# Products of constants that nobody reads, placed in TensorE's pauses of a two-block transformer kernel

### What does this kernel compute?

```python
# x, ctx: (8, 256, 128) f32; every weight and product is f32
x = x + tanh(g_xattn[0]) * softmax_attention(layernorm(x), ctx)     # 16 heads of 8: the "A" stage, with its front
x = x + tanh(g_ffn[0]) * local_transformer(layernorm(x))            # 2 layers: 8 heads of 64, window 64, then a gated FFN of 341
x = x + tanh(g_xattn[1]) * causal_linear_attention(layernorm(x), ctx)  # 16 heads of 8: "linear"
x = x + tanh(g_ffn[1]) * mixture(layernorm(x))                      # top 8 of 32 experts of 64, and a shared one

def _layer(x, ...):                      # of the local transformer
    q, k, v = split(shift_token(x) @ wqkv, 3)
    q, k = rotary(l2norm(q) * qs), rotary(l2norm(k) * ksc)
    x = x + local_attention(q, k, v) @ wo
    a, g = split(layernorm(shift_token(x)) * lg + lb @ w1 + b1, 2)
    return x + (a * gelu(g)) @ w2 + b2
```

### What does the change do?

A helper issues `n` products of two constant matrices (a 128x128 matrix of 1/128 and 512 columns of the constants) into a bank that nobody reads before it is written anew. It is called at ten places in TensorE's program: after the weights are turned and after the query projection in the front, around the centring of the two residuals, after the second and the third turning in each local layer, before the centring of the second sequence in each local layer, and in the linear attention after the last running sum, where a wait is added as well. In a turn that is 27 products, 23 in the first.

```diff
--- before.py
+++ after.py
@@ -665,6 +665,11 @@
                     for b in range(NB):
                         var_pe(0, b, 3 + 3 * b)
 
+                def kept_awake(n, to):
+
+                    for _ in range(n):
+                        mm(bank[to][:, :], mean, cf[:, 0:512], start=True, stop=True)
+
                 def context(n, to, w):
                     if n >= 2:
                         biased(bank[to][:, :], 128 * (n - 1), 128)
@@ -687,6 +692,7 @@
                     if before:
                         before["fill"](2)
                         before["weights_turned"]()
+                        kept_awake(4, 0)
                     else:
                         pe.wait_ge(s_constants_bf16, 16)
                     pe.wait_ge(s_padded, of(s_padded, 2))
@@ -704,6 +710,7 @@
                                   start=True, stop=True)
                     last.then_inc(s_projected, 1)
                     pe.wait_ge(s_projection_out, of(s_projection_out, 1))
+                    kept_awake(3, 6)
                     for t in range(T):
                         if t >= 2:
                             pe.wait_ge(s_q_stack_out, of(s_q_stack_out, t - 1))
@@ -827,10 +834,12 @@
                     back_A(1)
                     experts(STEPS)
                     result_A(0)
+                    kept_awake(1, 6)
                     centre_pe(xT, 0, 3, s_stream, NB + 1)
                     var_pe(1, 0, 3)
                     if before:
                         before["final_turned"]()
+                    kept_awake(1, 6)
 
                 def project(l, t):
                     pe.wait_ge(s_shifted, of(s_shifted, 2 * NB * l + t // TPB + 1))
@@ -868,8 +877,10 @@
                             if l == 0 and t == TPB:
 
                                 result_A(1)
+                                kept_awake(1, 0)
                                 centre_pe(xT, 1, 1, s_stream, NB + 2)
                                 var_pe(1, 1, 1)
+                                kept_awake(4, 0)
                             project(l, t)
 
                         def turned(m):
@@ -977,6 +988,8 @@
                         for bb in range(NB):
                             for m in ((0, 1, 2, 3), (6, 7))[bb]:
                                 turned(m)
+                                if m in (1, 2):
+                                    kept_awake(1, 0)
                             scores_for_max(bb)
 
                             if bb == 0:
@@ -1028,6 +1041,7 @@
                         hidden(0, 1)
                         output(1)
                         hidden(0, 2)
+                        kept_awake(3, 0)
                         centre_pe(hflat, 1, 1, s_shifted, 2 * NB * l + NB + 2)
                         var_pe(2 + l, 1, 1)
                         contracted(0)
@@ -1065,6 +1079,8 @@
                             last = mm(o, ones, kf[:, t - 1, :], start=False, stop=True)
                     last.then_inc(s_c_k_running, 1)
                     running(3)
+                    pe.wait_ge(s_c_times_q, of(s_c_times_q, 4))
+                    kept_awake(3, 7)
                     for b in range(NB):
                         for t in range(TPB * b, TPB * b + TPB):
                             pe.wait_ge(s_c_quotient, of(s_c_quotient, t + 1))
```

### Where does the old version spend its time?

One profiled execution on the slowest core, in us unless ns is written; L12 is line 12 of the kernel. 1 busy time (PEld: TensorE's weight loads), 2 busy tenths in 40 slices (PEclk: granted clock), 3 DMA queues, 4 the chain that ended last, 5 costly groups with the idle time before them and its releaser, 6 DMA issues.

```text
span 1312.3 us, 17245 instructions
## 1 busy us (share of the span) xinstructions
PE 1045.0 (80%) x6500; PEld 619.3 (47%) x6500; DVE 765.8 (58%) x1569; ACT 545.9 (42%) x1060; POOL 228.1 (17%) x248
## 2 busy tenths in 40 slices
PE   3877878866996888885799688777679878788788
PEld 3444646544342564653444356554434336556332
DVE  3646374365765737446585564745467564663566
ACT  3363454433443455433254436433325344634222
POOL 3013041220001305022000321312100041322100
PEclk9598989885997998987699799898779989998889
DMA  9020000001121000000012000000101200000021
GB/s 244 21 34 1 1 0 1 1 0 35 50 54 36 1 1 0 1 1 20 23 50 53 28 1 0 2 0 0 35 24 51 42 8 1 0 1 1 0 83 56
DMA packets 60866, 31.68 MB, mean 24 GB/s; under 512 B 38189, under 2 KB 51184, under 8 KB 60784
## 3 DMA queue, kind: packets, MB, share of 16 engines
q1 hardware_dynamic: 59684, 30.42, 8.6%
q10 hardware_dynamic: 972, 0.16, 0.1%
q0 software_dynamic: 128, 0.01, 0.0%
HBM read 28.02 MB, written 2.36 MB: 23 GB/s over the span
## 4 chain that ended last, share of the span: by engine, by line
PE 62%; DVE 24%; ACT 8%; issue 4%; DMA 1%; ACTq 0%; POOL 0%; DVEq 0%; SPq 0%
PE bank L843 5%; PE bank L1113 4%; PE bank L941 4%; PE bank L1106 4%; PE bank L1117 3%; PE bank L1012 3%; PE bank L901 3%; PE bank L927 3%; PE bank L766 2%; PE bank L972 2%; PE bank L631 2%; PE bank L723 2%; PE bank L942 2%; PE bank L751 2%; DVE mx L1721 2%
## 5 line engine op out<-in xcount | busy, mean ns | idle before, releaser
L573 POOL TENSOR_TENSOR arena<-arena,rot 128x256 f32<-128x256 f32 x64 | 51.0, 797 | 611.7 <-ACT arena L1309 611.7
L843 PE MATMUL bank<-w_qkv,hT 128*128 128x512 f32 x192 | 104.0, 688 | 24.4 <-DVE hT L1618 21.8
L1912 DVE SCALAR_TENSOR_TENSOR arena<-bank,vcol,wb 128x512 f32<-128x512 f32 x64 | 48.1, 751 | 87.2 <-ACT arena L1434 59.8
L1261 ACT ACTIVATE PT<-bank 128x512 f32<-128x512 f32 x128 | 69.5, 595 | 64.6 <-PE bank L751 64.3
L1592 DVE TENSOR_REDUCE mx<-bank 128x2 f32<-128x512 f32 x128 | 81.9, 684 | 13.4 <-PE bank L723 13.3
L1434 ACT ACTIVATE arena<-bank,vhalf 128x512 f32<-128x512 f32 (+1 forms) x68 | 46.7, 687 | 101.7 <-PE bank L1106 101.6
L1113 PE MATMUL bank<-nT,w_u 128*128 128x512 f32 x128 | 75.4, 673 | 4.5 <-DVE arena L1926 4.5
L1721 DVE TENSOR_REDUCE mx<-bank 128x2 f32<-128x384 f32 (+1 forms) x96 | 53.3, 597 | 41.7 <-PE bank L901 41.7
L1309 ACT ACTIVATE arena<-bank 128x512 f32<-128x512 f32 x64 | 37.9, 593 | 94.1 <-PE bank L843 94.0
L843 PEld LDWEIGHTS bank<-w_qkv,hT 128*128 128x128 f32 x192 | 40.8, 222 | 74.8 <-issue 54.8
L1366 ACT ACTIVATE PT<-bank 128x320 f32<-128x320 f32 x128 | 48.8, 433 | 64.9 <-PE bank L927 64.9
(11 more groups left out here) (229 smaller groups left out, 2226.1 us busy)
## 6 DMA issues: line engine op xcount, KB each, us to landing
wb<-w_dram SPq DMA_DIRECT2D x128, 128.0 KB, 2.9
w_qkv<-in_L_ffn_wqkv SPq DMA_DIRECT2D x2, 768.0 KB
x_tok<-in_x SPq DMA_DIRECT2D x4, 256.0 KB, 3.1
c_tok<-in_ctx SPq DMA_DIRECT2D x4, 256.0 KB, 3.8
order_dram<-att SPq DMA_DIRECT2D x16, 64.0 KB, 4.1
x_tok<-order_dram SPq DMA_DIRECT2D x8, 128.0 KB, 2.1
out<-o_out SPq DMA_DIRECT2D x4, 256.0 KB, 2.3
w<-in_L_ffn_w SPq DMA_DIRECT2D x2, 341.0 KB
```

What stands on the lines that cost most here:

```text
L573: nc.gpsimd.tensor_tensor(qk_s[:, m, :, 0:h2], qk[:, m, :, h2:LD], tab[:, :, 0:h2].to_broadcast([128, LH, h2]), ALU.mult)
L843: mm(bank[proj[n % 6]][:, :], hT[:, :, :].rearrange("p b n -> p (b n)")[:, 128 * t:128 * t + 128], w_qkv[:, l, INNER * part:INNER * part + ...
L1261: A(PT[:, n % 4, :, :].rearrange("p a b -> p (a b)"), bank[5 + n % 2][:, :], ACT.Exp, scale=float(DH) ** -0.5).then_inc(s_a_exp, 1)
```

### What were the times without the change?

| | |
|---|---|
| median of three runs | 1314.02 us (1313.04 to 1314.56) |
| profiled execution, its time | 1314.08 us |
| profiled execution, its span | 1312.3 us, 17245 instructions |
| mean granted TensorE clock | 0.894 |
| TensorE busy | 1045.0 us (80%), 6500 matmuls |
| TensorE weight loads busy | 619.3 us (47%) |
| VectorE busy | 765.8 us (58%) |
| ScalarE busy | 545.9 us (42%) |
| GpSimd busy | 228.1 us (17%) |
| chain that ended last | TensorE 62%, VectorE 24%, ScalarE 8%, issue 4% |

### What was expected?

TensorE was taken as the largest part of the chain of waits (62%), partly at half clock; gains of 16 us less 3.3 and some 4 gave about 8.5 us in each of four turns, 34 us, so 1280 us (1258 to 1304).

### Faster or slower?

Run time went down by 2.2%.

The changed kernel takes 1286.28 us, the median of five runs (1279.74 to 1287.30), against 1314.07 us (1313.04 to 1315.45) before. The ratio is 0.9778, with a 95% interval of 0.9758 to 0.9799: 27.8 us or 2.2% faster. The profiled execution is the quickest of the five, 1279.74 us with a span of 1277.9 us, so the traces differ by 34.4 us where the medians differ by 27.8 us.

A forecast was written before the change was run, and what follows sets the result against it.

The forecast's parts named there:

- a front: Start of a turn, granted 0.50 for a 20 us slice: could return up to half of 15.1 us; counted as 6 us.
- The start of the projection: First residual and its projection: holding the clock there was forecast to gain 2.5 us a turn.
- The stretch behind it: After the 3.94 us pause, where six matmuls take 4.41 us against 2.84 at full clock: forecast gain 1.6 us a turn.
- Its scores: Second local layer's scores: holding the clock there was forecast to gain 2.3 us a turn.
- its FFN: Second layer's FFN, which the forecast called the stretch at 563 us: forecast gain 2.5 us a turn.
- The cost of the products between the turnings of queries and keys: Two short products in the turning of queries and keys may cost about 0.5 us in each layer.
- The linear attention: Products added in the linear attention were forecast to gain 1.5 us a turn.
- The three before the centring of the second sequence in the first layer: Products in the first layer's 0.28 us pause: forecast to make the chain 2.3 us late.
- Falls that only move: Clock falls merely moved to the next pause: some 4 us a turn subtracted from the forecast gain.
- The sum: Whole turn: 16 us of gains, less 3.3 us cost and some 4 us moved falls, about 8.5 us.

### Why was the prediction right on the outcome, and where its steps failed?

The forecast was 1280 us (1258 to 1304), faster, for this reason: TensorE stands still in pauses of 3 to 4 us, its granted clock falls from 2.4 to 1.2 GHz in or after them, and products of constants in the pauses would hold it. The kernel took 1286.3 us, from 1314.1: inside the range, with 27.8 us gained where 34 were forecast.

**The main cause is the held clock, and it is shown.** With the same 104 products at the same places, with the same waits, but 8 columns wide instead of 512, the kernel took 1314.9 us, as long as before (1314.7 us beside it). At full width the time at 1.2 GHz went from 278 us (mean granted clock 0.894) to 77 us (0.970) in the profiled executions, and with it the time from 1314 to 1280 us there.

**What 200 us less of the low clock is worth.** The traces differ by 34 us, a sixth of it. The Trainium skill, page "TensorE: Matmul & The Clock Gate", section "Terms", prices throttled time at its length times one less the clock's share; an estimate by it is a gain of about 100 us here. The measurement decides: 34 us, or some 42 us with the 8 us added back that three misplaced products cost in the four turns (below). TensorE was often waiting in those stretches, as in the front, where it was busy for 15.1 of 20 us at half clock, and part of what it saves becomes a wait for VectorE. From the turned weights to the first scores of attention A the front went from 19.8 us at a granted 0.56 to 16.3 us at 1.00, and from there to the first scores less their maxima from 27.0 us at 0.76 to 24.7 us at 0.86. That is 5.7 us gained out of about 23 us less of the low clock (2 x 0.44 x 19.8 + 2 x 0.24 x 27.0 is 30 us before, 2 x 0.14 x 24.7 is 7 us after). The forecast had put a front at 6 us, with waits for VectorE as the reason for not taking more, and that held in the three fronts behind a turn; the first turn's, which has only three of the seven products, is part of the 4.0 us gained ahead of the first residual.

**The start of the projection: right in size, then given back.** The first residual and its projection were put at 2.5 us and gained 2.34 us. The stretch behind it, from the second sequence's residual to the first layer's scores, was put at 1.6 us and gained 0.25 us: its six matmuls did go from 4.41 to 2.84 us, but 1.2 us were lost ahead of them. VectorE rotates the queries and keys and then adds the residual with no pause (5.9 us of work), and was ready only 1.13 us sooner where TensorE was there 2.34 us sooner. Adding the two gains as if each stood on the chain was the error.

**The second layer.** Its scores were put at 2.3 us and gained 2.1 us together with the turning ahead of them; its FFN was put at 2.5 us and gained 1.5 us. The cost of the products between the turnings of queries and keys was put at 0.5 us in each layer and is 0.1 us in the first, where they fill pauses of 1.19 and 0.48 us; in the second it does not show beside the gain. Taking these away makes the kernel 1303.2 us, so they are worth 17 us. The traces of the two differ by 19.3 us: 10.8 us in the turning and scores of the second layer, 4.0 us in the first layer's scores and 4.5 us in the fronts (smaller differences elsewhere cancel), where falls appear that the changed kernel has not or has shorter.

**The linear attention: wrong.** It was put at 1.5 us a turn. With the three products and their wait taken out the kernel took 1285.1 us, as with them. The clock falls there in any case: in the kernel before at the first transpose of the quotients, behind a pause of 2.86 us, and with the products some 4 us behind that transpose, after pauses of 0.3 to 1.2 us with two transposes of 0.33 us and one product of 0.70 us between them.

**The products that cost.** The three before the centring of the second sequence in the first layer, where the pause was 0.28 us, were put at 2.3 us a turn. They cost 2.0 us; without them the kernel takes 1280.3 us, 6 us less than as changed. No fall of the clock stood there before and none comes when they go.

**Falls that only move.** The forecast set aside 4 us a turn for falls that come at the next pause instead. The whole term can't be read off by itself in the changed kernel; one case of it shows in the fourth turn, where the stretch from the second residual to the first layer's scores took 17.1 us and not 16.3 as in the other three. The mechanism is real: with the front's seven products alone the front gained 4 to 5 us in each of three turns, and the whole kernel only 8.9 us, because other stages got longer. The first residual's stage in the fourth turn went from 12.99 to 14.36 us, and the stretch behind the second residual in the third turn from 16.58 to 18.94 us.

**The sum.** Its terms give 16.4 us of gains, less 3.3 and 4 us, which is 9.1 us a turn and was rounded down to 8.5; counted from one turn's first residual to the next turn's, the profiled execution gained 9.6, 9.7 and 8.9 us, 4.0 us ahead of the first of them, and 2.2 us in what was left. That the sum came so near is in part luck. In the second turn the gains came to 11.7 us where 16.4 were forecast (most of it missing in the linear attention, in the stretch behind the second residual and in the second layer's FFN), and this was made up by 4 us set aside for moved falls and by 1.3 us less of cost. The other four executions were 6 to 7.6 us slower than the profiled one, at mean clocks of 0.958 to 0.961; they have no trace here, so in which stage they lost it stays open. The nearest trace is that of the kernel without the linear attention's products, at 1284.3 us and a clock of 0.957: against the changed kernel's trace it is 1.5 us longer ahead of the first residual, 1.1 and 1.3 us in the first two fronts, and 0.9 us behind the second residual in two turns.

### What carries over to other kernels?

When TensorE stands on the chain and its granted clock falls after pauses, wide products of constants into a free bank can hold it; count the gain stage by stage from the work that stands on the chain behind the fall (here a sixth of the low-clock time came back, or a fifth without the misplaced products), and not from the clock's mean. Fit the products to the pauses that the trace shows: three products in a pause of 0.28 us cost 2.0 us each time, while two of 0.86 us in pauses of 1.19 and 0.48 us cost 0.1 us; and three in a pause that was followed by more pauses did nothing. Test places together as well as alone, since one that holds the clock shifts where the next fall lands: with the front's products alone, a gain of 2.3 us in one stage was lost again in the next.

### What was not expected of the hardware?

- Two 512-column products per layer, 0.86 us each, between transposes of 0.66 us, kept the clock at 2.4 GHz through the second layer's scores, with the products elsewhere in place; without them it fell for up to 10 us and the kernel took 1303 us and not 1286.
- Products of the same number that were 8 columns wide, eight matmul records in 1.29 us, did not hold it at all: the mean granted clock was 0.893, against 0.894 before the change.
- The changed kernel's five executions range over 7.6 us at granted clocks of 0.958 to 0.970, and the kernel before over 2.4 us; four of the five lie within 1.6 us, and the profiled one stands 6 us below them. The Trainium skill, page "TensorE: Matmul & The Clock Gate", section "What's actually happening", says that the same kernel has more or fewer matmuls at the low clock from one start to the next; the clocks of these five executions differ in that way, and no run here shows whether the start is the cause.
- Much more time at the low clock can cost little. Without the three products of the first layer the mean clock was 0.955 (115 us at 1.2 GHz) over a span of 1278.8 us; as changed it was 0.970 (77 us) over 1277.9 us. The three products take 8.1 us of the second span and none of the first, so the 38 us more at the low clock cost some 9 us, 4.5 of them in the fronts and 3.3 ahead of the first residual.
